# One state-space scan layer: the output product turned round, the passes around it reordered

### What is the reference?

```python
xc = xc * jax.nn.sigmoid(xc)
dt = soft_clamp(jax.nn.softplus(xc @ W_dt.T + b_dt), 0.001, 0.1, 0.5)
Bp = xc @ W_B.T
Cp = xc @ W_C.T
A = -jnp.exp(soft_clamp(A_log, -5.0, 5.0, 0.5))
dA = jnp.exp(soft_clamp(dt[..., None] * A[None, None], -8.0, 8.0, 0.5))
dB = dt[..., None] * Bp[:, :, None, :]

def step(h, inp):
    dA_t, dB_t, x_t, C_t, t = inp
    h = h * dA_t + dB_t * x_t[:, :, None]
    nrm = jnp.sqrt(jnp.sum(h * h, axis=(1, 2), keepdims=True))
    fac = jnp.minimum(20.0 / (nrm + 1e-08), 1.0)
    h = jnp.where(t % 10 == 0, h * fac, h)
    y = jnp.einsum('bdn,bn->bd', h, C_t) + D_param * x_t
    return (h, y)
...
x_out = x_ssm * (gate * jax.nn.sigmoid(gate)) @ W_out.T
return x + scale * x_out
```

### What was edited?

In the second pass the output product is turned round: a block of C, padded with zeros to 80 columns (10 positions by 8 sequence halves), is the weights, the 128 columns of a state stream past it, and the ten products of a segment add up into one 80x128 tile, of which only the columns of their own position are not zero. So y comes as rows. GpSimdE writes the C block of a segment; its product for the decays is two instructions in place of four, and the power gives the reciprocal root at once. The first pass has a new order on all engines, a sequence further ahead, and splits B there on GpSimdE; a B part is stored once and spread by the load. The third pass takes y as rows, transposes it on TensorE, adds the residual on GpSimdE and loads four sequences ahead.

```diff
+                if n + 2 < B:
+                    after_normal(n + 2)
+                if 1 <= n <= B:
                     m = n - 1
-                    sp.wait_ge(skip_ready, n)
-                    sp.dma_start(skip_out[m], skip[:]).then_inc(skip_stored, 16)
+                    g, r = m // GRP, m % GRP
+                    sp.wait_ge(bc_ready, 2 * n)
+                    for h in range(2):
+                        at = (2 * r + h) * NS
+                        sp.dma_start(c_all[at:at + NS, g, SEG:SEG + L], bc[NS:2 * NS]).then_inc(c_moved, 16)
+                    sp.wait_ge(b_split, 5 * n)
+                    for i in range(3):
+                        sp.dma_start(b_parts[g, :, r, i].rearrange("c n t -> n c t"),
+                                     b_three[:, i].rearrange("n (c t) -> n c t", t=CHUNK)).then_inc(b_stored, 16)
...
+                    sp.wait_ge(skip_ready, n + 1)
+                    sp.dma_start(skip_out[n], skip[:]).then_inc(skip_stored, 16)
...
+            def split(n):
+
+                pool.wait_ge(bc_ready, 2 * (n + 1))
+                if n >= 1:
+                    pool.wait_ge(b_stored, 48 * n)
+                pool.tensor_copy(b_three[:, 0, text], bc[0:NS]).then_inc(b_split, 1)
+                pool.wait_ge(b_split, 5 * n + 1)
+                pool.tensor_tensor(b_rest[:], bc[0:NS], b_three[:, 0, text], ALU.subtract).then_inc(b_split, 1)
+                pool.wait_ge(b_split, 5 * n + 2)
+                pool.tensor_copy(b_three[:, 1, text], b_rest[:]).then_inc(b_split, 1)
...
+            turned(0)
             for n in range(B + 1):
                 if n < B:
-                    enter(n)
+                    conv(n)
+                    gates(n)
+                if n + 1 < B:
+                    turned(n + 1)
                 if n >= 1:
-                    rows(n - 1)
+                    rows(n - 1, (0, 1))
                 if n < B:
-                    inner(n)
+                    steps(n)
+                if n >= 1:
+                    rows(n - 1, (2, 3))
+                if n < B:
+                    b_and_c(n)
...
+            for n in range(B + 2):
+                if n + 2 < B:
+                    statistics(n + 2)
+                if n >= 2:
+                    low(n - 2)
+                if n + 2 < B:
+                    normalise(n + 2)
+                if 1 <= n <= B:
+                    final_dt(n - 1)
+                if n + 1 < B:
+                    transposed(n + 1)
+                if 1 <= n <= B:
+                    times_x(n - 1, (0, 1))
                 if n < B:
-                    transposed(n)
-                if n + 1 < B:
-                    statistics(n + 1)
+                    argument(n)
+                if n + 2 < B:
+                    second(n + 2)
+                if 1 <= n <= B:
+                    times_x(n - 1, (2, 3))
                 if n < B:
                     skipped(n)
-                if n + 1 < B:
-                    normalise(n + 1)
-                if n >= 1:
-                    times_x(n - 1)
-                    dve.wait_ge(high_ready, n)
-                    dve.wait_ge(dtx_ready, 4 * n)
-                    dve.tensor_tensor(dtx[:], dtx[:], part[:, 0], ALU.subtract).then_inc(rest_ready, 1)
-                if n + 1 < B:
-                    second(n + 1)
-                if n < B:
-                    argument(n)
-                if n >= 1:
-                    dve.wait_ge(mid_ready, n)
-                    dve.wait_ge(rest_ready, n)
-                    dve.tensor_tensor(part[:, 2], dtx[:], part[:, 1], ALU.subtract).then_inc(low_ready, 1)
-                if n + 1 < B:
-                    scaled(n + 1)
-                if n < B:
-                    final_dt(n)
...
+        cz = [[sb(f"cz{g}{k}", [P, SEG * (OUT + X)]) for k in range(2)] for g in range(2)]
...
+            def load_spread(g, n, k):
+                for x in range(X):
+                    sp.dma_start(spread[g][k][TERMS * x:TERMS * (x + 1), x].rearrange("r n t -> r (n t)"),
+                                 b_parts[g, bass.ds(n, 1), x // 2].squeeze(0).rearrange("i n t -> i (n t)").unsqueeze(0).to_broadcast(
+                                     [3, 3, NS * CHUNK])).then_inc(spread_in_k[g][k], 16)
...
             def product(g, k, m_k, at, half):
-                for d in range(64 * half, 64 * half + 64, 32):
-                    ins = pool.tensor_tensor(dta[g][k][:, d:d + 32].rearrange("p d t -> p t d"),
-                                             dtr[g][m_k][:, at:at + SEG, d:d + 32], wide(a_t[:, d:d + 32], 1, [P, SEG, 32]), ALU.mult)
-                return ins
+
+                d = 64 * half
+                return pool.tensor_tensor(dta[g][k][:, d:d + 64].rearrange("p d t -> p t d"), dtr[g][m_k][:, at:at + SEG, d:d + 64],
+                                          wide(a_t[:, d:d + 64], 1, [P, SEG, 64]), ALU.mult)
+
+            def spread_c(it, j, g):
+
+                at = it * BODY * SEG + j * SEG
+                blocks = cz[g][j % 2][:].rearrange("p (t r) -> p t r", t=SEG)[:, :, 0:X]
+                pool.tensor_tensor(blocks, c_all[:, g, bass.ds(at, SEG)].unsqueeze(2).to_broadcast([P, SEG, X]),
+                                   own_col[:].unsqueeze(1).to_broadcast([P, SEG, X]), ALU.mult).then_inc(cz_ready[g], 1)
...
-                            pool.tensor_tensor(root[g][:], norm[g][:], half_pow[:], ALU.pow).then_inc(root_ready[g], 1)
-                            pool.wait_ge(pool_own, 5)
-                            pool.wait_ge(root_ready[g], it * BODY + j)
-                            pool.tensor_scalar(over[g][:], root[g][:], 1e-8 / 20.0, 1.0, ALU.add, ALU.max).then_inc(over_ready[g], 1)
+                            pool.tensor_tensor(over[g][:], norm[g][:], minus_half[:], ALU.pow).then_inc(over_ready[g], 1)
                         product(g, j % 2, m % 2, (j % 2) * SEG, 1).then_inc(dta_ready[g], 1)
+                        if j >= 2 or past(it):
+                            pool.wait_ge(mm_y[g], it * BODY + (j - 1))
+                        spread_c(it, j, g)
...
             def outputs(it, j, g):
 
-                if j % 4 == 0:
-                    pe.wait_ge(cs_ready[g], it * 2 + (j // 4 + 1))
+                pe.wait_ge(cz_ready[g], it * BODY + (j + 1))
                 for t in range(SEG):
-                    ins = pe.matmul(yb[g][:, t * 2 * GRP:(t + 1) * 2 * GRP], state[g][j % 2][:, :, t],
-                                    cs[g][(j // 4) % 2][:, :, (j % 4) * SEG + t], start=True, stop=True)
+                    ins = pe.matmul(yb[g][0:OUT, 0:P], cz[g][j % 2][:, t * OUT:(t + 1) * OUT], state[g][j % 2][:, :, t],
+                                    start=(t == 0), stop=(t == SEG - 1))
                 ins.then_inc(mm_y[g], 1)
...
-                            dve.reciprocal(fac[g][:], over[g][:]).then_inc(fac_ready[g], 1)
+                            dve.tensor_scalar(fac[g][:], over[g][:], 1.0, None, ALU.min).then_inc(fac_ready[g], 1)
...
+    DEPTH = 4
...
+            def load(n):
+                k = n % DEPTH
+                r = n % GRP
+                of = y_in[n // GRP].rearrange("s (t x) d -> (s t) (x d)", t=SEG)
+                sp.dma_start(yr[:, k], of[FROM:FROM + L, 2 * r * P:2 * (r + 1) * P].rearrange("(c p) e -> p c e", p=P)).then_inc(y_loaded[k], 16)
+                sp.dma_start(sg[:, k], gate_in[n]).then_inc(g_loaded[k], 16)
+                sp.dma_start(skip[:, k], skip_in[n]).then_inc(g_loaded[k], 16)
+                sp.dma_start(base[:, k], base_view[n]).then_inc(r_loaded[k], 16)
+                sp.dma_start(x_rows[:, k], x_view[n]).then_inc(r_loaded[k], 16)
+
...
-            def load(n):
-                k = n % 2
-                sp.dma_start(yx[:, k, 0], y_in[:, n // GRP, :, n % GRP, FROM:FROM + L]).then_inc(loaded[k], 16)
-                sp.dma_start(yx[:, k, 1], gate_in[n]).then_inc(loaded[k], 16)
-                sp.dma_start(yx[:, k, 2], skip_in[n]).then_inc(loaded[k], 16)
-                for i in range(2):
-                    sp.dma_start(rows[:, k, i], views[i][n]).then_inc(loaded[k], 16)
-
-            load(0)
-            load(1)
+            for n in range(DEPTH):
+                load(n)
...
+                pool.wait_ge(scaled, n + 1)
+                pool.wait_ge(r_loaded[n % DEPTH], 32 * (n // DEPTH + 1))
+                pool.tensor_tensor(on[:, n % 2], on[:, n % 2], x_rows[:, n % DEPTH], ALU.add).then_inc(out_ready, 1)
...
+            def turned(n):
+                pe.wait_ge(y_loaded[n % DEPTH], 16 * (n // DEPTH + 1))
                 for g in range(2):
+                    for q in range(K):
+                        if n >= 1:
+                            pe.wait_ge(yg_ready, 4 * (n - 1) + 2 * g + q + 1)
+                        for c in range(4 * g, 4 * g + 4):
+                            ins = pe.transpose(bank[2 * g + q][:, (c % 4) * P:(c % 4 + 1) * P], yr[:, n % DEPTH, c, q * P:(q + 1) * P], ident[:])
+                        ins.then_inc(t_y, 1)
...
```

(180 more changed lines are left out.)

269 lines of the change are left out of this document (124 added, 145 removed).

### Where does the old version spend its time?

How to read it: one execution, slowest core, us unless ns; L and a number is a source line. 1 busy time by engine, 2 the same in 40 slices (tenths; PEclk the granted TensorE clock), 3 DMA queues, 4 the chain that set the end, 5 groups by cost and what they waited for, 6 DMA issues and landing times. The chain is left out here.

```text
span 6003.2 us, 88894 instructions
## 1 busy us (share of the span) xinstructions
PE 4708.2 (78%) x30300; PEld 3783.0 (63%) x30300; DVE 3364.3 (56%) x6945; ACT 2525.9 (42%) x5012; POOL 2205.9 (37%) x2323
## 2 busy tenths in 40 slices
PE   7888667777777777777776654599999999993587
PEld 4555445555555555555554322599999999983455
DVE  4545566666666666666665343355554455542488
ACT  4444344444444444444442343244444444431222
POOL 2333333433333333333330000455555555540233
PEclk9888789898889899888898877555555555556788
DMA  0000100000000000000001334955555555565200
GB/s 21 11 10 14 36 14 3 10 3 10 3 10 3 10 3 10 3 10 3 6 3 45 102 104 125 120 119 123 114 123 116 120 120 124 118 128 180 86 21 21
DMA packets 371779, 330.45 MB, mean 55 GB/s; under 512 B 230351, under 2 KB 341434, under 8 KB 353051
## 3 DMA queue, kind: packets, MB, share of 16 engines
q1 hardware_dynamic: 371419, 325.29, 23.9%
HBM read 248.10 MB, written 71.38 MB: 53 GB/s over the span
## 5 line engine op out<-in xcount | busy, mean ns | idle before, releaser
L2028 PE MATMUL c_y<-c_cs,c_state 128*128 128x8 f32 x4160 | 1051.3, 393 | 0.0
L2028 PEld LDWEIGHTS c_y<-c_cs,c_state 128*128 128x128 f32 x4160 | 1047.6, 346 | 0.0
L1922 POOL TENSOR_TENSOR c_dta<-c_dtr,c_a_t 128x320 f32<-128x320 f32 x848 | 725.9, 892 | 16.9 <-DVE c_a_t L2069 14.9
L2100 DVE TENSOR_TENSOR_SCAN c_state<-c_decay,c_u 128x1408 f32<-128x1408 f32 x208 | 641.4, 3083 | 5.4
L2018 PE MATMUL c_u<-c_par,c_spread 72*128 72x47 bf16 (+2 forms) x6240 | 480.4, 276 | 117.4 <-DMA c_spread<-scan_b_parts 117.4
L2018 PEld LDWEIGHTS c_u<-c_par,c_spread 72*128 72x128 bf16 x6240 | 487.6, 171 | 117.8 <-issue 116.9
L976 PE MATMUL b_bank<-b_w_qkv,b_hT 128*128 x768 | 434.3, 715 | 42.0 <-issue 28.8
L837 POOL TENSOR_TENSOR b_rstd<-b_var,b_minus_half 128x4 f32<-128x4 f32 x32 | 32.2, 1007 | 1069.7 <-DVE b_var L1136 1069.7
L1972 ACT ACTIVATE c_ys<-c_y 128x80 f32<-128x80 f32 x208 | 49.8, 239 | 818.4 <-PE c_y L2028 818.4
L966 PE MATMUL b_bank<-b_ident,b_rot 128*128 128x128 f32 x1024 | 172.4, 323 | 282.4 <-DVE b_rot L1200 282.3
L911 ACT ACTIVATE b_probs<-b_shifted_s 128x512 f32<-128x512 f32 x256 | 161.3, 630 | 541.9 <-DVE b_shifted_s L1226 541.9
(11 more groups left out here) (341 smaller groups left out, 10436.4 us busy)
## 6 DMA issues: line engine op xcount, KB each, us to landing
c_dtr<-scan_dt SPq DMA_DIRECT2D x110, 1280.0 KB, 8.7
c_par<-scan_part SPq DMA_DIRECT2D x108, 360.0 KB
scan_part<-c_part SPq DMA_DIRECT2D x48, 256.0 KB, 4.3
scan_y<-c_ys SPq DMA_DIRECT2D x52, 160.0 KB, 3.2
scan_gate<-c_sg SPq DMA_DIRECT2D x8, 1024.0 KB, 4.0
scan_skip<-c_skip SPq DMA_DIRECT2D x8, 1024.0 KB, 6.3
scan_dt<-c_dt SPq DMA_DIRECT2D x16, 512.0 KB, 8.4
c_yx<-scan_y SPq DMA_DIRECT2D x8, 1024.0 KB, 6.7
```

Of the source, the lines that this page charges most:

```text
L1922: ins = pool.tensor_tensor(dta[g][k][:, d:d + 32].rearrange("p d t -> p t d"), dtr[g][m_k][:, at:at + SEG, d:d + 32], wide(a_t[:, d:d + 32 ...
L2028: ins = pe.matmul(yb[g][:, t * 2 * GRP:(t + 1) * 2 * GRP], state[g][j % 2][:, :, t], cs[g][(j // 4) % 2][:, :, (j % 4) * SEG + t], start=T ...
L2100: dve.tensor_tensor_scan(state[g][j % 2][:].rearrange("p d t -> p (d t)"), decay[g][j % 2][:].rearrange("p d t -> p (d t)"), u[g][:, 0:PIT ...
```

### How long did it take before?

| what | value |
|---|---|
| median of three runs | 6006.69 us |
| profiled execution, its own time | 6005.04 us |
| its span | 6003.2 us |
| busy over the span: TensorE, VectorE, ScalarE, GpSimdE | 78%, 56%, 42%, 37% |
| granted TensorE clock, whole run (share of full speed) | 0.761 |
| granted clock 0 to 3150 us; 3300 to 3450; 4200 to 5400 | 0.89; 0.80; 0.50 |
| DMA share of 16 engines, 3750 to 3900 us; 4200 to 5400 us | 0.99; 0.57 |
| third pass: gating of successive sequences starts at | 5480.19, 5508.48, 5536.29 us |

### Did it help?

Faster: a run takes 7.8% less time than it did.

The changed kernel takes 5532.36 us (median of four, 5529.46 to 5562.51) beside 6009.75 before: a ratio of 0.922, with a 95% interval of 0.9189 to 0.9251. That is 477 us less, where 905 were forecast, and above the forecast's range. The profiled execution took 5562.51 us, 30 above the median, with a span of 5560.7.

The account below looks back on a forecast made before the run. TensorE limits the second pass; after the change GpSimdE would, at about 4.7 us a half step. Savings of 570 (second pass), 95 (spread of B), 160 (first pass) and 80 (third pass) sum to about 905 us: 5100 us, range 4960 to 5480.

Parts of the forecast that it names:

- the price of an output product: Second pass, TensorE: 80 columns loaded, 128 streamed; about 213 ns at the lower clock and 111 at the higher, from the third pass.
- the input products: Second pass, TensorE: 2.31 us a half step before, expected to halve with the clock to about 1.2 us.
- The next limit: Second pass: at the higher clock GpSimdE becomes the limit at about 4.7 us a half step, saving 570 us.
- The clock: Second pass: TensorE expected to go from its lower to its higher clock; if it stays low, the pass saves 160 us.
- The range's upper end: Whole kernel: 5480 us, the upper part of the range being the case in which the clock stays low.
- The first pass: VectorE's 171.4 us wait for the store of skip mostly goes, as it is issued a sequence earlier: about 160 us.
- The third pass: Some 28 us a sequence with loads two deep becomes about 18 with four deep, bound by bytes: 80 us saved.
- The spread of B: Around the second pass: of the 117.4 us that TensorE waits for the spread of B, about 95 go.
- The slower way: Second pass: weight loads unhidden at the lower clock, about 360 ns an output instruction, kernel at 6120 us; chance of slower 0.04.

### Why was the prediction wrong?

The forecast was 5100 us with 5480 as the upper end; the kernel took 5532. The way was right and most terms held, one large term did not. A half step below is one segment of ten positions for one of the two groups; the second pass has 208 of them.

- **The step that failed: the price of an output product.** The forecast took it from the third pass, as the nearest form: 128 columns loaded and 128 streamed, 213 ns at the lower clock and 111 at the higher, so 2.2 us for the twenty instructions of a half step. There the streamed columns lie side by side. In the second pass they are every eleventh float32 of the state tile, 44 bytes apart, and then an instruction takes about 0.22 us at either clock: twenty took 4.77 us at a granted clock of 0.50 and 4.72 at 1.00. This is the main cause of the missing gain, and the largest that the runs show: with the same products reading adjacent columns, and nothing else changed, twenty took 2.39 us at the higher clock, the second pass 1221.3 us in place of 1405.0 and the kernel 5318.0 in place of 5532. With steps of 1 and 2 columns twenty took 2.39 and 2.48 us, with 4 and 8 they took 4.75 and 4.83. So the step it is, and the forecast's price holds for adjacent columns.
- **The same fault in the input products.** They were halved with the clock, to 1.2 us a half step; they took 1.99. Their B weights lie 80 bytes apart: with adjacent weights the thirty took 1.30 us, with adjacent PSUM columns as well 0.91.
- **The next limit.** The forecast named GpSimdE, at 4.7 us a half step. With the state columns, B weights and PSUM columns all adjacent GpSimdE did set the pace between waits, but at 3.80 us; the term was too large. What the forecast did not see were DMA waits: with adjacent state columns ScalarE waited 194.7 of 800 us for a buffer of y to be stored. Four buffers a group in place of two removed that and brought the kernel with adjacent state columns from 5318.0 to 5241.9 us; with the stepped columns the same buffers changed nothing (5537.0 beside 5532). Then the loads were waited for, 71.1 us by GpSimdE and 79.7 by TensorE of 800. So the stepped columns hid a limit that alone would have kept the kernel from 5100.
- **The clock went as forecast.** The granted clock of the second pass went from 0.50 to 0.87, with TensorE streaming 128 columns an instruction in place of eight; no run varied that alone. But of TensorE's three groups only the norm's product went in step with it, 0.57 to 0.30 us a half step. In the outputs, 5.06 to 4.72 us is all that the turned product gave. The range's upper end was meant for a clock that stays low; by the forecast's own terms that case comes to about 5510 us (160 saved in the second pass and 335 elsewhere), so 5480 was too low for it.
- **The first pass:** 160 us forecast, 170 measured; VectorE's wait for the store of skip, 171.4 us, is 0.0 after. How much of the 170 is due to that wait is not shown, as the whole order of the pass changed and no run put one part back.
- **The third pass:** 80 us forecast, 89 measured, with 14 given back ahead of its first gating. That the size came out is in part luck: 18 us a sequence was forecast, and gating started every 12.6 us on the mean, but before the change the second sequence had followed the first after 11.0 us already, and not after 28.
- **The spread of B:** 95 us forecast, 54 measured. The wait of 117.4 us from which the 95 came is counted from TensorE's last product of the first pass on; some 32 us of it lie in the first pass, which has a term of its own, and the whole stretch from there to the first scan instruction was only 87.8 us. TensorE still waits 66.0 us there, counted the same way.
- **The slower way did not come:** weight loads that don't hide behind the streaming, 360 ns an output instruction at the lower clock. Twenty took 4.77 us there, under 240 ns each. The loads were the same in the run with adjacent columns, and it ran at 2.39 us for twenty at the higher clock.

So the 442.5 us between the two traces come from the first pass (170), the second (154), the third (89) and the start of the second (54), less 24 elsewhere. The second pass fell short by 416. By single traces, a moving operand that steps by 44 bytes accounts for 184 of them (1405.0 to 1221.3 us), and the stores of y behind it for 84 more (to 1137.8). What is left, some 150 us, stays open; with adjacent state columns and four buffers the waits for loads stand in its place, and no run took those away.

### What carries over to other kernels?

A matmul's price is taken from a row with the same steps in memory, not only the same sizes; where no such row exists, a run that reads adjacent columns tells what the step costs. When a group takes the same time at both levels of the clock, as the twenty outputs did (4.77 and 4.72 us), a higher clock buys nothing there until what holds it is found; here it was how its operand lies in memory. And when a stage is to become faster by a third, look at what its other engines leave unhidden then: a store that lands some 17 us after its issue came in time at 6.5 us a half step, and too late at 4.2.

### What did the runs show of the hardware?

- A float32 moving operand from SBUF streamed at full speed at steps of 1 and 2 elements (2.39 to 2.48 us for twenty instructions of 128 columns at the higher clock) and at half of it at steps of 4 and 8 (4.75 to 4.83) and of 11 (4.72). At the lower clock, steps of 1 and of 11 differed little (4.55 and 4.77). The Trainium skill's page "SBUF — State Buffer", section "Door 1: The DMA port swizzle", says that SBUF has lines of 16 bytes and that full bandwidth needs two hits on a line: the runs agree, as step 2 has two and step 4 one. The same section of the Trainium skill puts the free step at four float32; here four was already slow, and the measurement decides.
- With bf16 weights of 128 columns 80 bytes apart, thirty input products took 1.99 us with their PSUM columns 44 bytes apart and 2.02 with adjacent ones; with adjacent weights it was 1.30 us with PSUM columns 44 bytes apart and 0.91 with adjacent ones, all at the higher clock. The same section of the Trainium skill says that non-adjacent PSUM columns slow matmuls down: the last two numbers agree, and the first two show no such cost while the weights' step stands.
